# 16-head attention with a two-pass softmax: turns spread over four slots, and the exponentials' lag cut from ten slots to nine

### What does this kernel compute?

```python
q = _heads(x @ W_Q.T, B, T)
k = _heads(x @ W_K.T, B, T)
v = _heads(x @ W_V.T, B, T)
kp = _heads(x @ W_K_prime.T, B, T)
scores = jnp.einsum('bhqd,bhkd->bhqk', q, k) / SCALE
attn = jax.nn.softmax(scores, axis=-1)
out_std = jnp.einsum('bhqk,bhkd->bhqd', attn, v)
scores_p = jnp.einsum('bhqd,bhkd->bhqk', q, kp) / SCALE
attn_p = jax.nn.softmax(scores_p, axis=-1)
out_p = jnp.einsum('bhqk,bhkd->bhqd', attn_p, v)
out = alpha * out_std + (1.0 - alpha) * out_p
out = out.transpose(0, 2, 1, 3).reshape(B, T, C)
return out @ W_O.T
```

### What does the change do?

The one block of turns at a step's end (two fillers, the queries over all 512 columns, four tiles of maxima) becomes pieces: queries' left half and maxima tile 0 at slot r = 6, tiles 1 and 2 with the right half between them at r = 7, tile 3 at r = 0 of the next step. The fillers of that block go. The output's four transposes, in one block at r = 7, become two at r = 4 and two at r = 5, and VectorE's `output` moves from behind both maxima of r = 7 to between those of r = 5. The exponentials follow nine slots behind the maxima; their first two scores of a step come behind the weighing of their slot, not ahead of it. ScalarE's copy of the weighed sums moves with the lag from r = 4 to r = 3. The loop has 78 bodies and not 80.

```diff
@@ -341,9 +341,9 @@
 
         STEPS = 2 * G
         STEP = 8
-        EXP_AFTER = STEP + 2
+        EXP_AFTER = STEP + 1
         EXPS = STEP * STEPS
-        BODIES = EXPS + EXP_AFTER + 6
+        BODIES = EXPS + EXP_AFTER + 5
         ALL_FIVE = -(-2 * (EXPS - EXP_AFTER) // 3) * 3
 
         def exp_bank(m):
@@ -706,7 +706,7 @@
                 .then_inc(s_vaug, 1)
             for k in range(BODIES):
                 e, s, r = k - EXP_AFTER, k // STEP - 1, k % STEP
-                done = s - 1 if r == 4 and s >= 1 else None
+                done = s - 1 if r == 3 and s >= 1 else None
                 if 0 <= e < EXPS:
                     exps(e, done)
                 elif done is not None:
@@ -1053,9 +1053,10 @@
                     remainder(KINDS[2])
                 if k < EXPS:
                     maxima(2 * k)
+                if r == 5 and s >= 1:
+                    output(s - 1)
+                if k < EXPS:
                     maxima(2 * k + 1)
-                if r == 7 and s >= 1:
-                    output(s - 1)
             dve.wait_ge(s_att, G - 1)
             rows_ready(T)
             dve.wait_ge(s_lout, 1)
@@ -1424,16 +1425,19 @@
                 pe.matmul(ps[:, 3 + n % 3, :], q_max[r, g, qt * P:(qt + 1) * P], kk[r, g, a, :],
                           start=True, stop=True).then_inc(s_aps, 1)
 
-            def turn_maxima(s):
-
-                g, a = divmod(s, 2)
-                stir(7, 2)
-                pe.matmul(ps[:, 7, :], ident_r[:, :], q_max[:, g, :], start=True, stop=False, skip_group_check=True)
-                pe.wait_ge(s_amax, 16 * (s + 1))
-                for qt in range(T):
-                    last = pe.matmul(ps[:, 7, qt * P:(qt + 1) * P], mx[:, a, qt, :], ident_r[:, :],
-                                     start=False, stop=True, skip_group_check=True)
-                last.then_inc(s_mps, 1)
+            def queries_put(s, half):
+
+                cols = slice(half * (N // 2), (half + 1) * (N // 2))
+                pe.matmul(ps[:, 7, cols], ident_r[:, :], q_max[:, s // 2, cols], start=True, stop=False,
+                          skip_group_check=True)
+
+            def turn_maxima(s, qt):
+
+                pe.wait_ge(s_amax, 16 * s + 4 * (qt + 1))
+                last = pe.matmul(ps[:, 7, qt * P:(qt + 1) * P], mx[:, s % 2, qt, :], ident_r[:, :],
+                                 start=False, stop=True, skip_group_check=True)
+                if qt == T - 1:
+                    last.then_inc(s_mps, 1)
 
             def scores_for_exps(m):
 
@@ -1464,12 +1468,14 @@
                                      skip_group_check=True)
                 last.then_inc(s_pv, 1)
 
-            def turn_output(s):
-
-                pe.wait_ge(s_oT, s + 1)
-                for t in range(T):
+            def turn_output(s, half):
+
+                if half == 0:
+                    pe.wait_ge(s_oT, s + 1)
+                for t in (2 * half, 2 * half + 1):
                     last = pe.transpose(ps[:, 7, t * P:(t + 1) * P], oT[:, t * P:(t + 1) * P], ident)
-                last.then_inc(s_ops, 1)
+                if half == 1:
+                    last.then_inc(s_ops, 1)
 
             def project_values():
 
@@ -1499,11 +1505,15 @@
             free = (s_vaug, 1)
             for k in range(BODIES):
                 e, s, r = k - EXP_AFTER, k // STEP - 1, k % STEP
+                first = e % STEP == 0
                 for i in range(2):
                     if k < EXPS:
                         scores_for_maxima(2 * k + i)
-                    if 0 <= e < EXPS:
+                    if 0 <= e < EXPS and not first:
                         scores_for_exps(2 * e + i)
+                if r == 5 and s >= 1:
+                    turn_output(s - 1, 1)
+                    free = (s_onrm, s)
                 if k == 0:
                     project_heads(KINDS[2])
                 if k == 1:
@@ -1514,14 +1524,23 @@
                     stir(5, 2)
                 if 3 <= e < EXPS + 3:
                     weigh((e - 3) // 2, (e - 3) % 2)
+                if 0 <= e < EXPS and first:
+                    scores_for_exps(2 * e)
+                    scores_for_exps(2 * e + 1)
+                if r == 4 and s >= 1:
+                    pe.wait_ge(*free)
+                    turn_output(s - 1, 0)
+                if r == 6 and s + 1 < STEPS:
+                    pe.wait_ge(*free)
+                    queries_put(s + 1, 0)
+                    turn_maxima(s + 1, 0)
+                if r == 7 and s + 1 < STEPS:
+                    turn_maxima(s + 1, 1)
+                    queries_put(s + 1, 1)
+                    turn_maxima(s + 1, 2)
                 if r == 0 and 0 <= s < STEPS:
-                    pe.wait_ge(*free)
-                    turn_maxima(s)
+                    turn_maxima(s, 3)
                     free = (s_shift, s + 1)
-                if r == 7 and s >= 1:
-                    pe.wait_ge(*free)
-                    turn_output(s - 1)
-                    free = (s_onrm, s)
             stir(2, 8)
             turn_rows(2, att)
             stir(2, 2)
```

### Where does the old version spend its time?

The page is one execution under the profiler, slowest core; times in us unless marked ns, Lnnn a source line. Parts: engine busy times, 40 slices in busy tenths (PEclk is TensorE's granted clock), DMA queues, the critical chain, the costliest instruction groups (busy, mean ns, idle before and its releaser), DMA issues.

```text
span 344.8 us, 6027 instructions; the slowest of 8 cores (342.6 to 344.8 us)
## 1 busy us (share of the span) xinstructions
PE 291.1 (84%) x2229; PEld 160.3 (46%) x2229; DVE 231.2 (67%) x624; ACT 177.9 (52%) x357; POOL 97.3 (28%) x101
## 2 busy tenths in 40 slices
PE   0598979998999999999999988778778776877872
PEld 0484436553444444444443343335567543556642
DVE  3832672267788988988891027979872697887263
ACT  1363032203317977887796712356676356667610
POOL 2532209317000000000000002566552056655210
PEclk9999999999999999999999999899999999999998
DMA  7998000000242000000000000011100001110001
GB/s 137 276 310 311 23 1 2 1 1 0 55 102 75 0 3 0 2 2 0 3 2 0 2 0 1 0 32 30 32 19 2 0 0 30 33 32 17 1 0 31
DMA packets 7085, 13.53 MB, mean 39 GB/s; under 512 B 1952, under 2 KB 3104, under 8 KB 6928
## 3 DMA queue, kind: packets, MB, share of 16 engines
q1 hardware_dynamic: 6624, 12.58, 13.1%
q10 hardware_dynamic: 432, 0.57, 0.7%
HBM read 9.08 MB, written 0.26 MB: 27 GB/s over the span
## 4 chain that ended last, share of the span: by engine, by line
PE 51%; DVE 18%; issue 11%; ACT 7%; DVEq 6%; POOL 4%; POOLq 2%; DMA 1%; ACTq 0%
PE ps L1462 11%; PE ps L1424 8%; PE ps L1285 7%; PE ps L1450 5%; PE ps L1369 3%; ACT l_p L785 3%; PE ps L1382 2%; PE ps L1652 2%; DVE ssq L1121 2%; POOLq L484 2%; DVEq L1168 2%; POOL rn L558 1%; DVE arena L1153 1%; PE ps L1471 1%; DVE arena L1136 1%
## 5 line engine op out<-in xcount | busy, mean ns | idle before, releaser
L1027 DVE TENSOR_REDUCE mx<-ps 128x1 fp32r<-128x512 f32 x128 | 81.0, 685 | 10.9 <-PE ps L1424 9.7
L686 ACT ACTIVATE arena<-ps 128x512 f32<-128x512 f32 x128 | 69.5, 597 | 15.7 <-PE ps L1450 14.1
L1285 PE MATMUL ps<-calm 128*128 128x512 bf16 x221 | 58.6, 381 | 3.0 <-ACT kT L762 2.3
L1462 PE MATMUL ps<-arena,v_aug 128*32 128x256 f32 x512 | 40.3, 390 | 0.8
L1285 PEld LDWEIGHTS ps<-calm 128*128 128x128 bf16 x221 | 19.3, 99 | 31.0 <-issue 8.2
L558 POOL TENSOR_TENSOR rn<-ssq,small 128x8 f32<-128x8 f32 x16 | 27.6, 1724 | 21.1 <-DVE ssq L1124 21.1
L1424 PE MATMUL ps<-kk,q_max 32*128 32x512 f32 x128 | 33.1, 495 | 0.0
L785 ACT ACTIVATE l_p<-ps,l_nb,l_sc 128x128 f32<-128x128 f32 x64 | 24.1, 460 | 9.3 <-DVE l_nb L1169 9.2
L550 POOL TENSOR_TENSOR o_rows<-o_nrm 128x128 f32<-128x128 f32 x3 | 1.4, 455 | 97.1 <-DVE o_nrm L1039 97.1
L1450 PE MATMUL ps<-q_exp,kk 32*128 32x512 f32 x128 | 27.7, 411 | 0.0
L1554 PE MATMUL ps<-wqkv_sb,hT 128*128 128x512 f32 x48 | 24.7, 613 | 3.5 <-ACT hT L726 2.1
(11 more groups left out here) (241 smaller groups left out, 516.8 us busy)
## 6 DMA issues: line engine op xcount, KB each, us to landing
arena<-x SPq DMA_DIRECT2D x4, 448.0 KB, 10.2
arena<-arena SPq DMA_DIRECT2D x14, 128.0 KB, 2.4
wqkv_sb<-wqkv SPq DMA_DIRECT2D x1, 1536.0 KB, 14.5
kk<-near SPq DMA_DIRECT2D x14, 64.0 KB, 2.1
fw_sb<-fw SPq DMA_DIRECT2D x1, 682.0 KB, 15.8
wa_sb<-ew_a SPq DMA_DIRECT2D x1, 640.0 KB, 10.3
wd_sb<-ew_d SPq DMA_DIRECT2D x1, 640.0 KB, 12.5
arena<-c_rot SPq DMA_DIRECT2D x1, 512.0 KB, 11.5
```

The costliest lines, as they stand in the source:

```text
L686: act.activation(prob[:, w % 3, 2 * jp + i, :], ps[:, exp_bank(m), :], ACT.Exp, scale=HD ** -0.5).then_inc(s_exp, 1)
L1027: dve.tensor_reduce(mx[:, s % 2, qt, c:c + 1], ps[:, 3 + n % 3, :], AX.X, ALU.max, negate=True).then_inc(s_amax, 1)
L1285: pe.matmul(ps[:, bank, :], calm[:, 0:P], calm[:, :], start=True, stop=True)
L1462: last = pe.matmul(ps[32 * j:32 * j + 32, 6, half], v_aug[:, kt, 4 * (s // 2) + j, :], prob[:, w % 3, j, half], start=(kt == 0 and h == 0) ...
```

### How fast was the old version?

| what | value |
|---|---|
| time, median of 3 runs | 347.47 us (347.04 to 347.56) |
| the profiled execution: its own time | 346.36 us |
| its span on the slowest core | 344.8 us |
| TensorE matmul (PE) | 291.1 us, 84% |
| VectorE (DVE) | 231.2 us, 67% |
| ScalarE (ACT) | 177.9 us, 52% |
| L1027 DVE, maxima | 128 times 685 ns, 81.0 us |
| L686 ACT, exponentials | 128 times 597 ns, 69.5 us |
| granted TensorE clock, by core | 0.982 to 0.995 |

### Faster or slower?

New time over old: 0.9938, so faster.

The kernel takes 344.94 us (median of 15 runs, 343.61 to 351.99) against 346.85 us beside it: ratio 0.9938, 95% interval 0.9923 to 0.9952, so about 2.15 us less by the ratio. The forecast was 4.3 us less.

What follows compares the result with a forecast made beforehand. TensorE and VectorE were taken to share the limit. Per step 0.45 - 0.05 + 0.1 - 0.15 = 0.35 us, times eight turns 2.8 us, plus 1.5 us for the lag: 4.3 us less, 343.2 us, range 341.0 to 345.8.

Steps and rivals of the forecast that it cites:

- VectorE's gap behind the turns: At a step's end: VectorE's one large gap, 0.94 us, while TensorE runs its turning block for 1.17 us and scores nothing.
- the slots in between: Between the turning blocks: VectorE reduces without a gap for 9.06 us, 14 maxima in seven slots at 1.29 us.
- The fillers: In the block of turns: dropping its two filler matmuls gains 0.45 us a step, as their latencies overlap.
- The lag: One slot less of lag: one exp-only and one maxima-only slot go, one full slot comes, 1.5 us gained.
- The tight place behind that copy: A step's first exponentials, behind ScalarE's 0.59 us copy: ScalarE starves, its three banks hold TensorE up about 0.15 us.
- the strongest way to the other side: Wait for ScalarE's copy comes to 1.1 us a step, not 0.15: 7.6 us more, time 350.8 us; slower overall 0.06.
- The spreading: Transposes and maxima turns standing singly between slots: three score banks hide them from VectorE, another 0.1 us a step gained.
- The extra product for the queries in two halves: In the queries' turns: two half-width products cost one more weight load, estimated at 0.05 us a step.

### Why the prediction held, and why not for its reasons

The forecast was 343.2 us, with a range of 341.0 to 345.8; the kernel took 344.94 us. The direction and the range held, but largely by luck.

**The main cause.** The changed kernel is faster because an odd lag lets the four scores of a slot run at once on TensorE. With a lag of ten slots the scores for the maxima and those for the exponentials use the same two groups of 32 rows, with nine they use four different ones. With only this undone in the changed kernel (heads of the exponentials turned by two) it took 348.80 us, ratio 1.0073 to the kernel before, against 0.9938 as it is. With only this done in the kernel before, the lag left at ten, it took 341.40 us, ratio 0.9848. All else that the change does, taken together, made the kernel slower. The prediction didn't see this effect at all.

To use four groups is worth 0.75 us a step in the changed kernel (12.70 to 11.95) and 0.79 in the kernel before.

The chain of kernels, each with one thing more than the one above, as the time from the first maximum to the last copy of the weighed sums (medians over eight cores of one profiled execution, us) and as the length of a step in mid-attention:

| added | sum | difference | step |
|---|---|---|---|
| before | 112.60 | | 11.98 |
| exponentials' heads on the other row groups, lag ten | 107.14 | -5.46 | 11.19 |
| lag of nine (groups still apart) | 111.11 | +3.97 | 12.03 |
| two fillers taken out of the block of turns | 108.28 | -2.83 | 11.69 |
| turns and output spread: the kernel after | 109.66 | +1.38 | 11.95 |

The Trainium skill, TensorEngine Tiling (Array Packing), section "Key Properties", says that different tiles of the array can load weights and multiply in parallel. The trace agrees: on four groups the four scores start within 0.01 us and take 0.43 us to the next work, on two groups 0.66 us.

**What bounds a step.** The prediction named TensorE and VectorE together, with VectorE's gap behind the turns as the place to gain, and took the slots in between as VectorE's own, 1.29 us each. The first half was right. The second wasn't: with the scores on four groups 14 reductions took 8.71 us in place of 9.06, so part of the 1.29 us was small waits for TensorE that merged rows don't show.

**The fillers.** It priced them at 0.45 us a step. Taken out alone from the kernel before they gave 0.34 us a step (11.98 to 11.64) and 0.44 in the stretch ahead of the first copy into `q_exp`, 2.85 us in all, and the kernel took 343.65 us. The block went from 1.17 to 0.82 us. The Trainium skill, TensorE: Matmul & The Clock Gate, section "Wait — 56ns, not 53.3ns?", has 215.7 ns from start to start of matmuls with 512 columns, an estimate of 0.43 us for two. The block shows 0.35, and that decides.

**The lag.** The prediction took one slot out for 1.5 us; the end of the attention, behind the eighth copy into `q_exp`, is 2.1 us shorter. The tight place behind that copy, where the first exponentials of a step come late, was priced at 0.15 us a step, and this term was mis-sized by more than five times. With the row groups apart at either lag a step goes from 11.19 to 12.03 us, 0.84 more; with the groups shared and the turns spread, from 11.85 at a lag of ten to 12.70 at nine, 0.85 more. ScalarE has no scores for 0.80 us, TensorE then waits 0.51 us for a bank of its, and VectorE 0.72 us. Filling TensorE's wait with two fillers left the 0.71 us and the step as they were, so it is the bank that counts. What the prediction gave as the strongest way to the other side, this wait at 1.1 us a step and the time at 350.8 us, 3.3 us over the kernel before, is near what the changed kernel is with its row groups shared: 348.80 us, 2.25 us over it. The row groups gave 0.79 us a step back in the same edit, so that the lag alone seemed to cost 0.05.

**The spreading, the step that failed.** The prediction said that single pieces between slots would be hidden from VectorE by three score banks, worth another 0.1 us a step. The sign is wrong: at a lag of nine without fillers a step is 11.69 us with the turns in blocks and 11.95 spread; at a lag of ten 11.64 and 11.85. At the lag of ten VectorE's one gap of 0.60 us became three, of 0.52, 0.30 and 0.36. Which half costs was shown as well. With the turns of the maxima in one piece and the output still spread a step is 12.13 us, so spreading those turns gains 0.18, and the output's split and its move from slot 7 to slots 4 and 5 cost 0.44. The extra product for the queries in two halves, put at 0.05 us, doesn't show: the block takes 0.83 us with the queries whole or in halves.

Why the output's place matters is read from the traces. In the old place, behind slot 7, the four transposes delay the next scores just as VectorE does the output, 0.60 us of work that needs no scores: the delay is covered. In slots 4 and 5 nothing covers it: VectorE has used up its scores and waits 0.33 us behind the first two transposes at a lag of nine, and 0.52 us at a lag of ten (there in slots 5 and 6), where no stall comes before. And the output no longer gives TensorE time ahead of the block of turns: the wait behind the block was 0.61 us without it and 0.37 with it. These two waits sum to 0.57 us where the step grew by 0.44; they weren't changed one by one, so their shares are not shown.

**The clock.** The prediction left it out, and it may have cost a part of the gain. The time is that of the slowest of eight cores. Over 14 runs of the changed kernel the median core span is 341.4 us and the median of the slowest core's 343.0, 1.6 us apart; over 23 of the kernel before they are 343.7 and 344.8, 1.1 apart. In the profiled execution two cores went to half the clock for some 6 us behind the wait of 0.51 us for ScalarE, and that step took 14.2 us. The Trainium skill, TensorE: Matmul & The Clock Gate, section "What's actually happening", says that the clock follows how busy the engine has been of late; a fall behind a wait agrees. What makes it fall stays open. Core spans more than 1.8 us above the median were 10 of 112 in the changed kernel, 3 of 88 with the wait filled by two fillers, and 9 of 384 in the kernel before, which has no such wait. But with the turns of the maxima put back into one piece, a wait of 0.47 us in every step and no fillers, it was 1 of 80, and no core's clock fell in the attention of its profiled execution. So neither the wait nor the missing fillers alone explain it.

**The sum.** Forecast and measured, in us: fillers -3.6 and -2.8; the lag with its tight place -0.3 and +4.0; the spreading, with its extra weight load, -0.4 and +1.4; the row groups nothing and -5.5. In all -4.3, and -2.9 in the attention, 2.15 in the time. The time of 344.94 us lies inside 341.0 to 345.8 us because two large errors nearly cancel: the lag cost 4.3 us more than forecast, and the row groups, not foreseen, gave 5.5 us. That is luck.

### What carries over to other kernels?

When an edit shifts two interleaved streams of small matmuls against each other, look first at which row groups meet: the same four scores took 0.66 or 0.43 us, and this outweighed all that the edit was about. Read a feeding engine's pieces by what the fed engine does at that moment: a piece of 0.58 us was free where VectorE had 0.60 us of other work right then, and a piece of 0.37 us cost 0.33 to 0.52 us where VectorE had used up its scores. So a block isn't to be divided only because its gap is visible. And try the parts of a change apart, since here one of them hid the losses of the others.

### What did the runs show of the hardware?

- Four matmuls of 32 rows by 512 columns start together and take 0.43 us to the next work when they use four groups of 32 rows; on two groups, two matmuls each, 0.66 us. In a step of eight slots this is worth 0.75 to 0.79 us.
- VectorE's maximum over 128x512 from PSUM takes 0.68 us by its record, but back to back ten take 6.25 us, 0.62 us from start to start.
- One fall of the granted clock from 1.00 to 0.50 for about 6 us made the step 2.2 us longer (14.16 against 11.95), less than the 3 us of full-speed work that TensorE lost by it (an estimate: half of 6 us).
- A wait of 0.51 us in an otherwise busy step came ahead of such a fall on two cores of eight in one execution. In the executions of two kernels with a wait of 0.47 us in each step, one with the two fillers in the block and one without any in the steps, it came on no core.
